# Mamba decays between tokens by a VectorE scan over turned rows of per-token decays, in place of masked segment sums

## The diff under test

The array of masked decays, its segment sums and their exponential go. ScalarE takes exp(a) of the 8 columns of decays (with a bias of -10000 for token 0, so that its decay is 0). TensorE transposes, for each head, the column spread to 128 columns, which gives in PSUM 128 equal rows of the decays of the 128 tokens. A VectorE scan along each row multiplies by the decay and adds the identity's element, so E[j, i] is 0 before j, 1 at j, and the product after. The mask on B.C goes, as E is zero there; VectorE multiplies B.C straight from PSUM. Semaphores, constants, and scratch columns follow. The waits between taps of the convolution are kept for each working set, some scratch columns get names of their own, and all engines' orders in loop, filling and draining are written anew.

```diff
-_CONSTS = [("ident", P), ("center", T), ("after", T), ("upto", T), ("window", T), ("quad", 4), ("pair", 2)]
+_CONSTS = [("ident", P), ("idents", 3 * P), ("center", T), ("window", T), ("quad", 4), ("pair", 2), ("ones", 1), ("start", 1)]
...
     put("ident", np.eye(P))
     put("center", np.eye(T) - 1.0 / T)
-    put("after", (p > j) * 1.0)
-    put("upto", (p <= j) * 1.0)
+    put("idents", np.tile(np.eye(P), 3))
+    put("ones", np.ones((P, 1)))
+    put("start", (p == 0) * -1.0e4)
...
 ORDER = {
-    "PE": "3132414314323141323412431112144432143421421312421414",
-    "Activation": "344341324314141323123114123142231422414",
-    "DVE": "21124134114443423134343142414442241214141112314",
-    "Pool": "4322411441112",
+    "PE": "3134142143132341312413142123144431243421421312421414",
+    "Activation": "434342143314114132341213123142231422414",
+    "DVE": "211432141144423144343434132414442214214141113124",
+    "Pool": "1413244241112",
 }
...
         at4, place = [], 0
-        for width in (CD, UNIT, CD, UNIT, UNIT, DI, T):
+        for width in (CD, UNIT, CD, UNIT, UNIT, DI):
             at4.append(A4[:, place:place + width])
             place += width
-        work4 = [Work4(at4, at4[6], x4, x5, P_4, 4),
-                 Work4([Q2["sa"][:, 0:CD], K2["sa"][:], V2["sa"][:, 0:CD], PA2["sa"][:], PB2["sa"][:], inT[:]],
-                       Q2["sa"][:, CD:CD + T], x2, xa, X2["sa"], 2)]
+        work4 = [Work4(at4, x4, x5, P_4, 4),
+                 Work4([Q2["sa"][:, 0:CD], K2["sa"][:], V2["sa"][:, 0:CD], PA2["sa"][:], PB2["sa"][:], inT[:]], x2, xa, X2["sa"], 2)]
...
-        _mamba = [(n, HM) for n in ("dtp", "ab", "u", "den", "s", "sq", "po", "dt", "a")]
+        _mamba = [(n, HM) for n in ("dtp", "ab", "u", "den", "s", "sq", "po", "dt", "a", "dec")] + [("r3", 1), ("t3", 1)]
...
             def m_seg(t):
                 m = W4(t)
-                need(t, "m_aV", "m_conv")
-                for half in range(2):
-                    mm = pe.matmul((m.Pc, m.Pd)[half], C("after"), m.aV[:, half * BANK:(half + 1) * BANK], start=True, stop=True)
-                mm.then_inc(sem["m_seg"], 1)
+                need(t, "m_dec", "m_conv")
+
+                for h in range(HM):
+                    of_head = sm(m.part, "dec", h, h + 1).to_broadcast([P, T])
+                    mm = pe.transpose(m.P_4[:, h * T:(h + 1) * T], of_head, ident)
+                    if h % 4 == 3:
+                        mm.then_inc(sem["m_seg"], 1)
...
             def m_sq(t):
                 m = W4(t)
                 need(t, "m_sum")
-                ones = C("upto")[:, T - 1:T]
-                product(m.Pd[:, 0:1], [m.junk3[:, 0:T]], [ones]).then_inc(sem["m_sq"], 1)
+                product(m.Pd[:, 0:1], [m.junk3[:, 0:T]], [C("ones")]).then_inc(sem["m_sq"], 1)
...
             def m_decay(t):
                 m = W4(t)
-                need(t, "m_seg", "m_xs")
-                act.activation(m.E_at, m.P_4, ACT.Exp).then_inc(sem["m_E"], 1)
+                need(t, "m_a")
+                act.activation(sm(m.part, "dec"), sm(m.part, "a"), ACT.Exp, bias=C("start")).then_inc(sem["m_dec"], 1)
...
-                "m_squares": [m_squares], "m_hat": [m_norm], "m_dtz": [m_gate], "m_tap0": [m_last_tap], "m_tap3": [m_tanh],
-                "m_seg": [m_decay], "m_heads": [m_gsquares], "hat3": [norm3],
+                "m_squares": [m_squares], "m_hat": [m_norm], "m_dtz": [m_gate], "m_tap0": [m_last_tap], "m_tap1": [m_decay], "m_tap3": [m_tanh],
+                "m_heads": [m_gsquares], "hat3": [norm3],
                 "c3_s": [lambda t: softmax(t, "c3", 0, W4(t).probs3)], "c3_p": [turned3], "c3_m": [mixed3],
...
-            taken = [0] * CC
+            taken = {}
 
             def m_tap(d):
 
@@ -1359,17 +1361,23 @@
                     m = W4(t)
                     if d == 1:
                         need(t, "m_acc")
+                        taken[m.part] = [0] * CC, 0
+                    mine, reached = taken[m.part]
+                    beside = steps[0] == reached
+                    if d > 1 and not beside:
+                        after(steps[0])
                     for c in range(CC):
-                        if d > 1:
-                            after(taken[c])
+                        if d > 1 and beside:
+                            after(mine[c])
                         to = m.acc[:, c * T + d:(c + 1) * T]
                         ins = dve.scalar_tensor_tensor(to, m.P_4[:, c * T:(c + 1) * T - d],
                                                        half_cw[:, c * TAPS + TAPS - 1 - d:c * TAPS + TAPS - d],
                                                        to, ALU.mult, ALU.add)
                         if d < TAPS - 1:
-                            taken[c] = step(ins)
+                            mine[c] = step(ins)
                     if d == TAPS - 1:
                         ins.then_inc(sem["m_conv"], 1)
+                    taken[m.part] = mine, steps[0]
                 return run
 
             def m_silu(t):
@@ -1377,14 +1385,21 @@
                 need(t, "m_th")
                 dve.scalar_tensor_tensor(m.xbcT, m.th, 1.0, m.acc, ALU.add, ALU.mult).then_inc(sem["m_xs"], 1)
 
+            def m_decays(t):
+                m = W4(t)
+                need(t, "m_xs")
+                for half in range(2):
+                    dve.wait_ge(sem["m_seg"], t.value(2, half + 1))
+                    at = slice(half * BANK, (half + 1) * BANK)
+                    ins = dve.tensor_tensor_scan(m.E_at[:, at], m.P_4[:, at], cst[:, 0:BANK], 0.0, ALU.mult, ALU.add)
+                ins.then_inc(sem["m_E"], 1)
+
             def m_mix(t):
                 m = W4(t)
-                need(t, "m_xhG")
+                need(t, "m_xhG", "m_E")
                 xh = heads(m.Pc, HM)
                 dve.tensor_tensor(heads(m.dbx, HM), xh, each(sm(m.part, "dt"), HDM), ALU.mult)
-                then(dve.tensor_tensor(m.Gm, m.Pd[:, 0:T], C("upto"), ALU.mult))
-
-                dve.tensor_tensor(heads(m.aV), heads(m.E_at), spread(m.Gm, HM), ALU.mult).then_inc(sem["m_M"], 1)
+                dve.tensor_tensor(heads(m.aV), heads(m.E_at), spread(m.Pd[:, 0:T], HM), ALU.mult).then_inc(sem["m_M"], 1)
...
             def normed3(t):
                 m = W4(t)
                 need(t, "c3_rstd")
-                normed(m.part, m.x5[:], m.hat3, sm(m.part, "r"), "c3_hat")
+                normed(m.part, m.x5[:], m.hat3, sm(m.part, "r3"), "c3_hat")
...
-            def rsqrt(part, out, src, scale, eps, name):
-
-                t = sm(part, "t1", 0, 1)
+            def rsqrt(part, out, src, scale, eps, name, at="t1"):
+
+                t = sm(part, at, 0, 1)
...
                 then(pool.tensor_tensor(a, dt, neg_A[:], ALU.mult))
-                then(pool.tensor_scalar(a, a, DECAY_FLOOR, None, ALU.max))
-                need(t, "m_xbc")
-
-                pool.tensor_tensor(heads(m.aV), spread(C("upto"), HM), each(a, T), ALU.mult).then_inc(sem["m_aV"], 1)
+                pool.tensor_scalar(a, a, DECAY_FLOOR, None, ALU.max).then_inc(sem["m_a"], 1)
...
             def deviation3(t):
                 m = W4(t)
                 need(t, "c3_var")
-                rsqrt(m.part, sm(m.part, "r"), sm(m.part, "mv", 1, 2), 1.0, 1e-5, "c3_rstd")
+                rsqrt(m.part, sm(m.part, "r3"), sm(m.part, "mv", 1, 2), 1.0, 1e-5, "c3_rstd", "t3")
```

More of the change, by code:

```diff
@@ L119 @@
 ORDER = {
-    "PE": "3132414314323141323412431112144432143421421312421414",
-    "Activation": "344341324314141323123114123142231422414",
-    "DVE": "21124134114443423134343142414442241214141112314",
-    "Pool": "4322411441112",
+    "PE": "3134142143132341312413142123144431243421421312421414",
+    "Activation": "434342143314114132341213123142231422414",
+    "DVE": "211432141144423144343434132414442214214141113124",
+    "Pool": "1413244241112",
 }
 HEAD = {
[L128 to L131, removed]
+    "PE": "ooobobobooooboboboboboboooooooboooobebebabeaaaeabebecaedeeddadadcadacecdcdcecedececdceecihgifgfgigfghgihfihfigifhiigffigfgifhffigihihfhfhifi",
+    "Activation": "oooobobobobbobobobobabeeaaebeeedaacdadaedacdcceddeccecdcecfgfgifghgfififhgiihigfigighfgihfhihfhfi",
+    "DVE": "oooboboobobbboooooooooboooooobooeabebabeeaebbbeabddadaadddeacdeccecececeeeehidhcififgiifgfhfgffifgfgfgfihfiffhfihfihifigiifih",
+    "Pool": "ooboooobbbaaebdeeaedcexhdffihfgiifiih",
 }
 TAIL = {
[L135 to L138, removed]
+    "PE": "bdbadadbaddbdbdddcbdcbdacadcdabdbcbaadadcabagcagggfacfgacgcfafgefefiefgigiegeffieieeiefieeieifieieehjhjhjhhjhjjhhhjjhjhjhjjhjhhjj",
+    "Activation": "ababaddbdadbddadacdbdcbdbcbabdcacgacggfacaecgfffgegeiegfigeefififeieiifieieehjhjhjhjhjhjhjhjhjhhjj",
+    "DVE": "cadddadbdcdaabadbadcbadbdabdaddadacaaadcgcgaagbcagggcfaefefgfeeefeefgeieeeieieeiieiefeiehjhjhhhjhhjjhjjhjhhjhjhhjjjjhhjhjjhj",
+    "Pool": "abcadddcddaagcgefegeeihjhjhhjj",
 }
@@ L170 @@
     "sa_xnT", "sa_k_sb", "sa_v_sb", "sa_oT_sb", "ca_cnT", "ca_xnT", "ca_k_sb", "ca_v_sb", "ca_oT_sb",
```

(12 more changed lines are left out.)

## What the kernel has to compute

```python
z, xBC, dt = split(_rms(x, norm_w) @ in_proj_w)
dt = softplus(dt + dt_bias)                       # (L, 8 heads)
xBC = silu(causal_conv_of_4(xBC))                 # xh (L, 8, 64), Bm (L, 128), Cm (L, 128)
decay = exp(dt * -exp(A_log))                     # (L, 8)
dbx = dt[..., None] * xh
def step(h, inp):                                 # over the 128 tokens
    dec, u, bt, ct = inp
    h = h * dec[:, :, None, None] + u[..., None] * bt[:, None, None, :]
    return h, einsum('bhpn,bn->bhp', h, ct)
y = scan(step) + D_skip * xh
return resid + _rms(y * silu(z), gnorm_w) @ out_proj_w
```

## The kernel as it stood

| | |
|---|---|
| time, median of 3 (lowest to highest) | 1285.97 us (1283.28 to 1286.2) |
| span of the profiled execution | 1284.9 us |
| mean granted TensorE clock | 0.985 |
| PE busy (share, matmuls) | 1225.8 us (95%, 9644) |
| DVE busy | 883.1 us (69%) |
| ACT busy | 770.2 us (60%) |
| POOL busy | 332.6 us (26%) |
| chain that ended last, by engine | PE 89%, DVE 5%, ACT 2%, issue 1%, DMA 1%, POOL 1% |

### Profiler output for the unedited kernel

The page is one execution under the profiler, slowest core; times in us unless marked ns, Lnnn a source line. Parts: engine busy times, 40 slices in busy tenths (PEclk is TensorE's granted clock), DMA queues, the critical chain, the costliest instruction groups (busy, mean ns, idle before and its releaser), DMA issues.

```text
span 1284.9 us, 27988 instructions
## 1 busy us (share of the span) xinstructions
PE 1225.8 (95%) x9644; PEld 988.3 (77%) x9644; DVE 883.1 (69%) x3414; ACT 770.2 (60%) x2658; POOL 332.6 (26%) x750
## 2 busy tenths in 40 slices
PE   5899899999999999999999999999999999999887
PEld 3568687788788787788788788878878787788665
DVE  4674667687686768678686867768676876836464
ACT  3447457565766756576775757576575655655533
POOL 2111441312314141222314131231414123112150
PEclk9899899999999999999999999999999999999899
DMA  7730001001010100001010100101010010000000
GB/s 219 290 120 13 34 2 43 13 11 44 0 49 4 49 4 25 28 8 45 0 49 4 44 9 8 45 0 49 4 49 4 16 37 34 5 6 1 9 1 13
DMA packets 28620, 44.67 MB, mean 35 GB/s; under 512 B 4716, under 2 KB 20620, under 8 KB 28056
## 3 DMA queue, kind: packets, MB, share of 16 engines
q1 hardware_dynamic: 26264, 31.42, 7.4%
q0 software_dynamic: 2304, 12.58, 2.7%
HBM read 37.64 MB, written 6.35 MB: 34 GB/s over the span
## 4 chain that ended last, share of the span: by engine, by line
PE 89%; DVE 5%; ACT 2%; issue 1%; DMA 1%; POOL 1%; SPq 0%; DVEq 0%; POOLq 0%
PE psum L574 57%; PE psum L568 11%; PE psum L759 5%; PE psum L782 4%; PE psum L625 3%; PE psum L821 2%; PE psum L876 1%; PE psum L836 1%; PE psum L647 1%; PE psum L916 1%; PE psum L677 1%; ACT A L938 1%; PE psum L891 1%; DVE A L1175 1%; ACT A L930 0%
## 5 line engine op out<-in xcount | busy, mean ns | idle before, releaser
L938 ACT ACTIVATE A<-A,small_ 128x128 f32<-128x128 f32 x640 | 248.5, 396 | 49.6 <-DVE small_ L1175 49.6
L930 ACT ACTIVATE A<-psum 128x512 f32<-128x512 f32 (+2 forms) x231 | 155.7, 700 | 173.7 <-PE psum L568 152.9
L568 PE MATMUL psum<-cst,A 128*128 128x128 f32 x888 | 131.5, 281 | 20.8 <-DVE A L1287 6.9
L568 PEld LDWEIGHTS psum<-cst,A 128*128 128x128 f32 x888 | 101.9, 143 | 43.8 <-issue 14.5
L938 ACT ACTIVATION_READ_ACCUMULATOR A<-A,small_ 128x1 f32 x640 | 125.0, 195 | 0.0
L1501 POOL TENSOR_SCALAR small_<-small_ 128x1 f32<-128x1 f32 x96 | 22.6, 236 | 370.1 <-DVE small_ L1189 203.7
L1175 DVE CUSTOM_DVE_ANT_0 A<-psum,cst 128x128 f32<-128x128 f32 x256 | 56.7, 287 | 66.6 <-PE psum L625 66.4
L1175 DVE CUSTOM_DVE_ANT_0 A<-psum,bias 128x128 f32<-128x128 f32 x264 | 58.4, 287 | 63.3 <-PE psum L759 63.3
L1185 DVE TENSOR_TENSOR A<-A,small_ 128x1024 f32<-128x1024 f32 x80 | 98.3, 1229 | 2.7
L938 ACT ACTIVATE sa_p<-sa_p,small_ 128x128 f32<-128x128 f32 x248 | 96.1, 398 | 4.3 <-DVE small_ L1175 4.3
L1366 DVE SCALAR_TENSOR_TENSOR A<-psum,half_cw,A 128x127 f32<-128x127 f32 (+2 forms) x270 | 70.7, 344 | 32.0 <-ACT A L1062 32.0
(11 more groups left out here) (314 smaller groups left out, 2886.8 us busy)
## 6 DMA issues: line engine op xcount, KB each, us to landing
kv_rows<-A SPq DMA_DIRECT2D x16, 256.0 KB
IN<-in_tokT SPq DMA_DIRECT2D x15, 256.0 KB, 2.6
A<-bias_rows SPq DMA_DIRECT2D x1, 2048.0 KB, 10.0
Wsakv<-in_wsa_kv SPq DMA_DIRECT2D x1, 2048.0 KB, 11.6
Wcakv<-in_wca_kv SPq DMA_DIRECT2D x1, 2048.0 KB, 12.8
ctx_end<-in_tokT SPq DMA_DIRECT2D x16, 128.0 KB, 2.2
out<-x_out SPq DMA_DIRECT2D x16, 128.0 KB, 1.7
IN<-in_ctx SPq DMA_DIRECT2D x15, 128.0 KB, 2.0
```

What stands on the lines that cost most here:

```text
L568: mm = pe.transpose(out[:, c * P:(c + 1) * P], src[:, c * P:(c + 1) * P], ident)
L930: return act.activation(out, in_, ACT.Copy)
L938: ins = act.activation(p[:, h * T:(h + 1) * T], p[:, h * T:(h + 1) * T], ACT.Exp, scale=-1.0, bias=sm(part, "nm", w * HU + h, w * HU + h + 1),
```

## A guess before measuring

The prediction took the loop to be bound by TensorE alone and summed 10.3 (loop) + 3 (filling and draining) + 2 (draining) - 1 (slow scan) to about 14 to 15 us, forecasting 1271.5 us, range 1263 to 1280.

## On the chip

Run time stayed within half a per cent, down by 0.36%.

The changed kernel takes 1280.9 us (median of 5, 1279.4 to 1282.3), the kernel before 1285.56 us (median of 5 beside it): ratio 0.9964, 95% interval 0.9952 to 0.9977. It is 4.7 us faster, where 14.5 us were forecast. In a later comparison it took 1279.95 us against 1285.49, ratio 0.9963 (0.9944 to 0.9983).

The account below looks back on a forecast made before the run.

Parts of the forecast that it names:

- The loop is bound by TensorE alone (73.98 of 74.00 us busy).: Loop: only what TensorE issues counts; VectorE has 54.9 us, ScalarE 48.2 and GpSimd 19.6.
- TensorE's saving as the loop's, 11 turns or 10.3 us: Loop: 0.94 us less TensorE work per batch shortens the 11 turns by about 10.3 us.
- Two products of 1.81 us are replaced by eight transposes of 0.87.: TensorE, each batch: the segment-sum products give way to a turn of eight tiles, 0.94 us less.
- The scan takes 1.2 to 2.4 us and stays hidden if the new order gives room.: VectorE in the loop: even at 2.4 us of scan it comes to about 57 of 73 us.
- The other side: VectorE delivers late in every turn, TensorE waits 1.5 us, 1293 us.: Loop: VectorE at 78% delivers softmax steps late; with worse filling about 1293 us; chance of slower 0.06.
- Filling and draining together gain about 4 us.: Outside the loop: 3 us from five batches' shorter TensorE work, perhaps 2 more in draining, less 1 for a slow scan.
- a slow scan with 1 us for each of the last two batches: Draining: a slow scan in place of the exponential gives back about 1 us for each of the last two batches.
- The 2 us for the GpSimd spread and the slow multiply: Draining: the 1.90 us GpSimd operation and the 2.82 us VectorE multiply beside it go, perhaps 2 us gained.

## Looking back

### Why the prediction was wrong

It forecast a gain of 14.5 us, and 4.7 came. The main cause: **the new order of TensorE in the loop takes away the 3.6 us of other work (the stage ca_v, the values of the cross-attention) that stood between the product of the gate z and the next use of its PSUM bank by m_xbc (the product that feeds the convolution), and TensorE now stands idle for 0.9 us in every turn.** The new orders with the old operations cost 1.03 us a turn, the new operations under these orders save 0.85, and the loop turn goes from 73.59 to 73.77 us.

The rows of one turn of the changed kernel show the chain (timeline of all engines):

```profile
464.35 2.03 PE L574 MATMUL psum<-A,Wmi 128*128 128x128 f32 x16
...
466.46 0.28 DVE L1177 CUSTOM_DVE_ANT_0 A<-psum,cst 128x128 f32<-128x128 f32 x1
...
466.68 0.15 DVE L1350 TENSOR_TENSOR small_<-psum,row 128x8 f32<-128x8 f32 x1
...
466.81 1.13 PE L625 MATMUL psum<-A,IN 64*128 64x512 f32 x4 [0.21 <-DVE small_ L1177]
466.87 0.17 DVE L1351 SCALAR_TENSOR_TENSOR small_<-small_ 128x8 f32<-128x8 f32 x1
467.07 0.21 ACT L1055 ACTIVATE small_<-small_ 128x8 f32<-128x8 f32 x1 [2.77 <-DVE small_ L1351]
467.18 0.58 ACT L1057 ACTIVATE A<-psum 128x512 f32<-128x512 f32 x1
...
467.79 0.69 DVE L1354 SCALAR_TENSOR_TENSOR A<-A,psum 128x512 f32<-128x512 f32 x1 [0.76 <-ACT A L1057]
```

TensorE's product of z ends at about 466.3. VectorE is then still at the row minima of layer 0's softmax (L1177, until about 466.7), and only behind them does it prepare dt, until 467.0. ScalarE's exponential waits for this dt, and the tanh of z stands behind the exponential in ScalarE's order. Then VectorE multiplies until 468.48, and only after that TensorE overwrites the bank with m_xbc; it starts at 468.63, after 0.69 us idle. The other 0.21 us are a wait for the row minima themselves. The kernel before had the same chain, hidden (its timeline):

```profile
466.33 2.03 PE L574 MATMUL psum<-A,Wmi 128*128 128x128 f32 x16
...
468.20 3.60 PE L574 MATMUL psum<-Wcakv,A 128*128 128x512 f32 x8
...
469.28 0.69 DVE L1352 SCALAR_TENSOR_TENSOR A<-A,psum 128x512 f32<-128x512 f32 x1 [0.76 <-ACT A L1055]
...
471.73 1.13 PE L625 MATMUL psum<-A,IN 64*128 64x512 f32 x4
472.79 2.94 PE L574 MATMUL psum<-A,Wmi 128*128 128x128 f32 x24
```

The multiply ended at 469.97 and m_xbc began at 472.79, 2.8 us later, with the work of ca_v in between.

Point by point:

- *The loop is bound by TensorE alone (73.98 of 74.00 us busy).* Right for the kernel before. The step built on it failed: it took that fullness over to the new order and so booked TensorE's saving as the loop's, 11 turns or 10.3 us. Measured over ten turns it was 1.9 us the other way. The order was in the diff, and the stages of TensorE could have been listed from it.
- *Two products of 1.81 us are replaced by eight transposes of 0.87.* The term was nearly right: 0.97, so 0.84 saved; with the new orders held the same, 0.85 a turn. Where ca_v is put back between the two products, on TensorE and ScalarE, the saving shows in full: a turn takes 72.76 us, 0.83 less than before, and the kernel 1269.2 us, 15.7 us less than the kernel before beside it; in another comparison it took 1268.7 us beside 1279.95 of the changed one. (One stage of layer 0, l0_p0, moved in the same edit; it stood behind m_xbc in both orders.)
- *The scan takes 1.2 to 2.4 us and stays hidden if the new order gives room.* It takes 1.21 us per half, 2.34 us for both in a timeline: near the upper bound. It is hidden in the changed kernel's loop: with an elementwise multiply in its place (0.68 us per half) a turn was 73.78 us against 73.77. But the condition is a narrow one. With the old orders and the scan right behind silu, TensorE waited 1.04 us a turn for the copy that stood behind the scan, and the kernel took 1294.0 us; with the scan one stage later in the loop (and the new filling and draining) 1272.9.
- *The other side: VectorE delivers late in every turn, TensorE waits 1.5 us, 1293 us.* The changed kernel has a small form of this, 0.9 us a turn, but with the orders for its cause: the kernel before with the new loop orders, without a scan, waits for the same line as long and takes 1295.7 us. The named mechanism, a VectorE that is late because of the scan, appeared where the scan was in the wrong place (the 1.04 us above) or made twice (1302.0 us in one execution, TensorE waiting 1.4 us a turn).
- *Filling and draining together gain about 4 us.* They gained 7.7 us in the two profiles. The 1.3 us of filling isn't established: three executions with the old filling, the kernel before among them, reached the first loop turn's group at 260.9 to 263.0 us, the changed kernel at 261.8 and 259.4. The 6.4 us of the draining came neither from the operations nor from the order alone: the kernel before with the new draining order took 1289.5 us beside its 1283.3, and the kernel with ca_v put back took 6.2 us more with the old draining order, in comparisons whose granted clock in the draining differed. The prediction charged a slow scan with 1 us for each of the last two batches; at the last batch but one TensorE waited 3.5 and 6.9 us for it in two executions of the changed kernel, where it had waited 1.2 us for the exponential; but with an elementwise multiply in the scan's place it still waited 5.6 us, so most of this wait isn't the scan's length. The 2 us for the GpSimd spread and the slow multiply have little support: none of TensorE's waits in the old draining names GpSimd, and at the last batch TensorE was at its dummy products until about 1242 us, while the spread had ended at 1240.9. No run took the spread away alone, so the cause of the draining's gain stays open.

### What to carry to other kernels

When one engine is full in a loop, a cheaper operation on it pays only if the order around it leaves the engine full. So read a new order stage by stage: for each bank that is written again, add up the chain that frees it on the other engines and the work that stands in between; here a chain with 2.8 us of slack lost its 3.6 us of cover. A stage moved on one engine may have to move on the engine that empties its banks too: with ca_v moved on TensorE alone the kernel took 1321.7 us, with ScalarE's copies of it moved along 1269.2. And a mean load tells little of how much more an engine can take at one place: VectorE was busy for 77% of a turn with the scan hidden and for 78% with the scan made twice, where TensorE waited; the room was 0.6 to 1 us.

### What the runs showed of the hardware

The VectorE scan of 128x512 f32 out of PSUM takes 1.208 us, an elementwise multiply of the same operands 0.683, a ratio of 1.77. The Trainium skill ("DVE: opcode table, instruction layouts, handler registers and perf-mode slots", section 6) puts the built-in scan at half throughput. The trace comes near to it: the two times would fit a factor of 2 exactly if 0.16 us of each were a part that both have, an estimate from these two figures; no run varied the width.

In the draining of the kernel before, the multiply of 128x1024 with two SBUF inputs took 2.82 us where it ran beside the GpSimd operation of 1.90 us, and 1.22 us without it. In the changed kernel, with one input in PSUM and no such GpSimd operation, all 16 of them lie within 1.209 and 1.211 us; 15 are in this row:

```profile
L1402 DVE TENSOR_TENSOR A<-A,psum x15: 1209/1210/1211, 197.0 to 1236.1; 128x1024 f32<-128x1024 f32 x15
```

The Trainium skill ("VectorE: DVE Perf Modes", section "Two Vector instructions with no wait between them") names, in a rule on hangs and without a time, a second SBUF read interface that VectorE uses for an instruction with two SBUF inputs and shares with GpSimd. The slow case has two such inputs. That the sharing is what made it slow isn't shown: no run here took the input or the GpSimd operation away alone.

The loop turn repeats to 0.01 us from one execution to another (73.77 and 73.77; 72.76 and 72.76), while the same code's start up to the first loop turn's group varied by 2.4 us (261.78 and 259.38 in two executions of the changed kernel). So a change in a loop is better read from the period than from the whole time.
